# Attention scores of the second query tile from rounded halves, with four query buffers, three units of lead, and normalising by one scalar per row

## The chip, the cores and the metric

The kernel runs on one core of a Trainium2 chip. The metric is device time in microseconds of one execution. Each engine of the core has a program of its own, written by hand in one block per engine: TensorE (PE; its weight loads are PEld), VectorE (DVE), ScalarE (ACT), GpSimd (POOL), and SyncE (SP), which issues most of the transfers. They wait for each other by counting semaphores alone, and each engine works its instructions off in the order in which they are written.

## The reference

One adaptive-layernorm transformer layer in float32, for 16 batches of 256 tokens with 256 features:

```
mod = (silu(c) @ wmod).reshape(16, 6, 1, -1)         # sa, ca, ga, sb, cb, gb; |ga|, |gb| at least 0.25
h = layernorm(x) * (1 + ca) + sa
x = x + ga * attention(h)
h = layernorm(x) * (1 + cb) + sb
x = x + gb * ffn(h)

# attention: 16 heads, queries through a 192-wide bottleneck, keys and values from one 64-wide latent
q = rmsnorm(h @ wq_a.T, q_norm_w) @ wq_b.T           # per head 128 plain + 64 rotary columns
kv_c, k_pe = split(h @ wkv_a.T)                      # 64 latent + 64 rotary columns, shared by all heads
k_nope, v = split(rmsnorm(kv_c, kv_norm_w) @ wkv_b.T)
scores = einsum('bqhd,bkhd->bhqk', [q_nope, rope(q_pe)], [k_nope, rope(k_pe)]) * 192 ** -0.5
probs = softmax(where(causal, scores, lowest))
attn = einsum('bhqk,bkhd->bqhd', probs, v) @ wo.T
```

The feed-forward part selects the best 256 of each batch's 256 tokens by router score, that is all of them, and works on them with weights sigmoid(router) and a gelu of 1024 columns; the change does not touch it.

## The kernel before, in words

There are three stages: projections of all batches (to about 90 us), attention (to about 680 us), and the feed-forward part. Weights are folded so that a head's query is a vector of 64 latent and 64 rotary columns, which is scored against 64 latent and 64 rotary columns of the keys: the contraction over 128 partitions covers one head. Attention is a loop over 16 batches, each unrolled into 8 units `p` (`NP`); a unit is a pair of heads `j`. Batch 0 and batch 15 are written out, the others run in a loop on each engine. A running number `u = 8 b + p` counts units, and most semaphores count up to it.

For each unit TensorE does this, in its order: `scores`: for each head the first query tile of 128 rows against the first 128 keys (near, 128 columns), and the second tile against all 256 keys (far), in plain float32; `turn_probs`: six transposes of the normalised probabilities of the unit two earlier; `queries`: ten matmuls of 256 columns that make the queries of the unit two later, from operands that are split in a rounded part and the rounded rest (`q_hi`, `q_lo`; float32r), three products for one float32 product; and, once in four units, `weigh` (probabilities times latents) and parts of `project` (the output matrix, in the same three products, by the helper `three`).

A near or far score lands in `bank[1 + j]`. VectorE (`masked`, L916 and L918) adds the mask and takes the row minimum (scores are negated). ScalarE (`exps`) takes the exponential and the row sum. VectorE inverts the four row sums (`invert`, L944), one unit later. GpSimd (`normalise`, L1559) multiplies the probabilities by the inverse: one instruction for the near parts of both heads, 2 x 128 elements, and one for the far parts, 2 x 256, with the inverse broadcast along the row. Then come the transposes, and `keep_pt` copies them out (one head on VectorE, one on ScalarE).

The queries of a unit come out of `bank[0]`. VectorE (`rotate`) multiplies by the cosine and shuffles rows, GpSimd (`finish_rope`, L1544 to L1549) multiplies by the sine and adds, in three instructions that wait for each other, and ScalarE (`latent_rows`) copies the latent rows. All of it ends in `query`, which has two buffers. GpSimd's program for a unit is `finish_rope` of the next unit, then `normalise` of the one before, and once a batch `add_out` (L1587), the addition to the residual.

Two further names: `split_q` (L900, L904) takes the rounded query input from the exact one on VectorE once a batch, with both inputs in SBUF; `limited_gates` (L1522 to L1536) limits the gates in the first stage on GpSimd, with TENSOR_SCALAR instructions on 16 partitions.

## Time and profile before

| | |
|---|---|
| median of 3 runs | 882.83 us (882.65 to 883.41) |
| profiled execution | 883.48 us, span 881.7 us |
| TensorE busy in the span | 858.1 us, 97% |
| GpSimd, VectorE, ScalarE busy | 690.7, 630.6, 621.0 us |
| granted TensorE clock | 1.0 of full speed in every slice |
| largest groups | L1559 (normalise) 210.1 us, L1316 (exponentials) 226.1 us, L589 (scores) 108.6 and 104.7 us |

A share of busy time is an average over the three stages. Busy time of TensorE is the union of its matmuls, whose ends are modelled, so the chain that ended last and the distance from start to start say more than a matmul's duration.

### The profile page before, as it was taken

The numbers are of one execution on the slowest core, as the hardware profiler recorded it, in microseconds if no ns is written. First come the engines' busy times: TensorE is split into PE (matmuls) and PEld (weight loads), VectorE is DVE, ScalarE is ACT, GpSimd is POOL, SyncE is SP. The second block draws the span as 40 slices with busy tenths as digits, with TensorE's granted clock in tenths as the row PEclk, the third lists the DMA queues.
The fourth block names the chain that finished last, engine by engine and source line by source line (L and its number), as shares of the span: only waits on it lengthen the run. The fifth ranks groups of instructions, "written<-read, shape, count | busy, mean of one in ns | idle before, by whom it ended". The sixth has DMA issues, their size and how long they took to land.

```text
span 881.7 us, 23982 instructions
## 1 busy us (share of the span) xinstructions
PE 858.1 (97%) x6856; PEld 782.6 (89%) x6856; DVE 630.6 (72%) x2704; ACT 621.0 (70%) x2109; POOL 690.7 (78%) x890
## 2 busy tenths in 40 slices
PE   6999999999999999999999999999998999999997
PEld 4677789999899998999989999899987999999997
DVE  6887667676676766767667676676767787777875
ACT  3687778777777777777777777777766655566553
POOL 2888888888988889888898888988887276767663
PEclk9999999999999999999999999999999999999999
DMA  9801000000000000000000000000003012211111
GB/s 316 253 2 45 1 3 8 0 6 0 6 6 0 6 0 6 6 0 6 0 6 6 0 6 0 6 6 0 6 1 115 13 60 59 59 55 46 49 46 42
DMA packets 20159, 27.63 MB, mean 31 GB/s; under 512 B 2240, under 2 KB 16320, under 8 KB 19616
## 3 DMA queue, kind: packets, MB, share of 16 engines
q1 hardware_dynamic: 19040, 26.81, 9.6%
q10 hardware_dynamic: 1056, 0.41, 0.2%
q0 software_dynamic: 32, 0.03, 0.1%
q8 instruction: 14, 0.23, 0.1%
q14 instruction: 17, 0.14, 0.1%
HBM read 22.99 MB, written 4.26 MB: 31 GB/s over the span
## 4 chain that ended last, share of the span: by engine, by line
PE 88%; POOL 4%; DVE 4%; issue 1%; ACT 1%; ACTq 0%; POOLq 0%; DVEq 0%
PE bank L589 18%; PE bank L617 10%; PE bank L448 10%; PE bank L449 10%; PE bank L450 10%; PE bank L600 9%; PE bank L568 3%; PE bank L574 3%; PE bank L569 3%; PE bank L575 3%; PE bank L570 3%; PE bank L486 2%; POOL probs L1559 1%; PE bank L670 1%; POOL rms_r L1500 1%
## 5 line engine op out<-in xcount | busy, mean ns | idle before, releaser
L1559 POOL TENSOR_TENSOR probs<-probs,row_inv 128x256 f32<-128x256 f32 (+1 forms) x256 | 210.1, 842 | 30.2 <-DVE row_inv L944 22.3
L1316 ACT ACTIVATE probs<-scored,row_min 128x128 f32<-128x128 f32 (+1 forms) x512 | 226.1, 445 | 1.2
L1326 ACT ACTIVATE pt<-bank 128x384 f32<-128x384 f32 x128 | 63.1, 493 | 117.9 <-PE bank L600 117.9
L916 DVE CUSTOM_DVE_ANT_0 scored<-bank,mask_pad 128x128 f32<-128x128 f32 x256 | 73.4, 287 | 99.4 <-issue 88.8
L1547 POOL TENSOR_TENSOR query<-pe_rot,pe_cos 64x256 f32<-64x256 f32 x128 | 92.9, 726 | 31.9 <-ACT query L1306 26.6
L589 PE MATMUL bank<-key_t,query 128*128 (+2 forms) x512 | 108.6, 335 | 1.7 <-POOL query L1549 1.6
L918 DVE CUSTOM_DVE_ANT_0 scored<-bank,mask_pad 128x256 f32<-128x256 f32 x256 | 107.4, 420 | 0.0
L600 PE MATMUL bank<-ident,probs 128*128 128x128 f32 x768 | 105.7, 274 | 1.5 <-DVE pt L937 1.0
L600 PEld LDWEIGHTS bank<-ident,probs 128*128 128x128 f32 x768 | 90.2, 141 | 17.8 <-POOL probs L1559 5.9
L589 PE MATMUL bank<-key_sw,query 128*128 (+2 forms) x512 | 104.7, 327 | 0.0
L1549 POOL TENSOR_TENSOR query<-pe_rot,pe_cos 64x256 f32<-64x256 f32 x128 | 94.1, 735 | 10.1
L1544 POOL TENSOR_TENSOR pe_rot<-pe_rot,rope 128x256 f32<-128x256 f32 x128 | 94.1, 735 | 9.8 <-DVE pe_rot L929 7.2
L1316 ACT ACTIVATION_READ_ACCUMULATOR probs<-scored,row_min 128x1 f32 x512 | 96.8, 189 | 0.0
L617 PE MATMUL bank<-pt,lat_now 128*64 128x256 f32 (+1 forms) x1024 | 90.3, 329 | 0.0
L928 DVE TENSOR_TENSOR pe_cos<-bank,rope 128x256 f32<-128x256 f32 x128 | 54.4, 425 | 48.8 <-PE bank L575 34.5
L568 PE MATMUL bank<-q_hi,wq_hi 128*128 128x256 f32 x256 | 83.1, 324 | 1.7 <-ACT query L1306 1.7
L617 PEld LDWEIGHTS bank<-pt,lat_now 128*64 128x64 f32 x1024 | 64.1, 137 | 22.8
L589 PEld LDWEIGHTS bank<-key_sw,query 128*128 128x128 f32 x512 | 77.3, 191 | 6.6
L1048 DVE TENSOR_TENSOR act_lo<-act_full,act_hi 128x512 fp32r<-128x512 f32 x64 | 60.4, 946 | 22.0 <-ACT act_full L1440 21.6
L448 PE MATMUL bank<-wq_hl,act_hi 128*128 128x256 f32 x256 | 73.6, 288 | 2.6 <-DVE act_lo L1048 2.5
L589 PEld LDWEIGHTS bank<-key_t,query 128*128 128x128 f32 x512 | 67.5, 190 | 8.5 <-issue 5.3
L448 PE MATMUL bank<-wout_hi,o_hi 128*128 128x256 f32 x256 | 72.6, 284 | 1.6 <-DVE o_lo L948 1.6
(168 smaller groups left out, 2692.3 us busy)
## 6 DMA issues: line engine op xcount, KB each, us to landing
mod_h<-mod_rows SPq DMA_DIRECT2D x16, 256.0 KB, 3.5
out_x<-f_out SPq DMA_DIRECT2D x15, 256.0 KB, 2.2
x_sb<-in_L_attn_hidden_states SPq DMA_DIRECT2D x3, 1024.0 KB, 15.5
mod_g<-mod_rows SPq DMA_DIRECT2D x16, 128.0 KB, 2.9
gate_a<-mod_rows SPq DMA_DIRECT2D x16, 128.0 KB, 2.9
qn_t<-in_L_ffn_w SPq DMA_DIRECT2D x2, 1024.0 KB, 7.6
wqn_nat<-in_wqn_rows SPq DMA_DIRECT2D x1, 1536.0 KB, 14.5
wmod_late<-in_L_wmod SPq DMA_DIRECT2D x1, 1024.0 KB, 12.5
```

The costliest lines, as they stand in the source:

```text
L448: mm(out_ap, lh, rh, start=start, stop=False, **kw)
L449: mm(out_ap, ll, rh, start=False, stop=False, **kw)
L568: mm(dst[tile], wq_hi0[:, w[tile]], q_hi0[:, :], start=(tile == 0), stop=False, skip_group_check=True)
L589: last = mm(bank[1 + j][:, q0:q0 + n], query[:, p % 2, j * S + q0:j * S + q0 + P], key, start=(q0 == 0), stop=True, skip_group_check=True)
L600: last = nc.tensor.transpose(bank[3 + j][:, n * P:n * P + P], probs[:, p % 2, j, n * P:n * P + P], ident[:, :])
L617: last = mm(bank[5 + i // 2][64 * j:64 * j + 64, (i % 2) * S + S - n:(i % 2) * S + S], lat_now[:, k * KL:k * KL + KL], pt[:, i, j, c0:c0 + ...
L918: v.tensor_tensor_reduce(out=o[:, P:SCORE], in0=s[:, P:SCORE], in1=mask_pad[:, :], scale=-SCALE, scalar=3.0e38, op0=ALU.add, op1=ALU.min, ...
L1316: last = a(probs[:, p % 2, j, c], scored[:, p % 2, j, c], ACT.Exp, scale=-1.0, bias=row_min[:, p % 2, n:n + 1], accum_out=row_sum[:, p % 2 ...
L1544: g.tensor_tensor(pe_rot[:, p % 2, :], pe_rot[:, p % 2, :], rope[:, S:2 * S], ALU.mult).then_inc(pool_step, 1)
L1547: g.tensor_tensor(query[0:64, p % 2, S:2 * S], pe_rot[0:64, p % 2, :], pe_cos[0:64, p % 2, :], ALU.add).then_inc(pool_step, 1)
L1549: g.tensor_tensor(query[64:128, p % 2, 0:S], pe_rot[64:128, p % 2, :], pe_cos[64:128, p % 2, :], ALU.add).then_inc(a_query, 1)
L1559: last = g.tensor_tensor(part, part, inv[:, :, t:t + 1].broadcast_to([P, 2, n]), ALU.mult)
```

## The change

The far scores are no longer plain float32. ScalarE rounds the second tile of both heads' queries once a unit (`round_late`, to `late_hi`) and the keys once a batch (`round_key`, to `key_hi`), VectorE takes the rounded rest (`split_late`, `split_key`), and TensorE makes the far scores in the three products of `three` (`far_scores`). The near scores stay as they were (`near_scores`); the transposes stand between the two. `query` has four buffers: three in one tile, `query_3` in memory that `mod_g` uses later, whose first two loads therefore wait for the last score. Queries are made three units ahead in place of two, the rotation too, `finish_rope` and `latent_rows` two ahead in place of one. `invert` stands in the unit's own turn. GpSimd normalises first and finishes the rotary part after it, and the far probabilities are normalised head by head, with one scalar per row in place of the broadcast product.

```diff
-            def scores(b, p, first=False):
+            def near_scores(b, p, first=False):
...
                 for j in range(2):
                     if not first:
                         pe.wait_ge(a_masked, 2 * u - 1 + j)
-                    for q0, n in ((0, P), (P, S)):
-                        key = (key_t[:, bass.ds(b * S, n)], key_sw[:, bass.ds((b % 2) * S, n)])[j]
-                        last = mm(bank[1 + j][:, q0:q0 + n], query[:, p % 2, j * S + q0:j * S + q0 + P], key,
-                                  start=(q0 == 0), stop=True, skip_group_check=True)
+                    key = (key_t[:, bass.ds(b * S, P)], key_sw[:, bass.ds((b % 2) * S, P)])[j]
+                    mm(bank[1 + j][:, 0:P], query[p % 4][:, j * S:j * S + P], key, start=True, stop=True, skip_group_check=True)
+
+            def far_scores(b, p):
+
+                u = NP * b + p
+                pe.wait_ge(a_late, u + 1)
+                if p == 0:
+                    pe.wait_ge(k_split, 2 * (b + 1))
+                for j in range(2):
+                    cols = bass.ds((b % 2) * 2 * S + j * S, S)
+                    last = three(bank[1 + j][:, P:SCORE], (late_hi[:, p % 2, j, :], late_lo[:, p % 2, j, :]),
+                                 (key_hi[:, cols], key_lo[:, cols]), False, True, skip_group_check=True)
                     last.then_inc(a_score, 1)
...
+            def split_late(b, p):
 
                 u = NP * b + p
-                if not isinstance(b, int) or u >= 2:
+                dve.wait_ge(a_late_hi, u + 1)
+                src = query[p % 4].rearrange("p (j n) -> p j n", j=2)[:, :, P:S]
+                v.tensor_tensor(late_lo[:, p % 2, :, :], src, late_hi[:, p % 2, :, :].bitcast(F32), ALU.subtract).then_inc(a_late, 1)
...
+            def round_late(b, p):
+
+                u = NP * b + p
+                act.wait_ge(a_query, u + 1)
+                act.wait_ge(a_latq, u + 1)
+                if not isinstance(b, int) or u >= 2:
+                    act.wait_ge(a_score, 2 * (u - 1))
+                src = query[p % 4].rearrange("p (j n) -> p j n", j=2)[:, :, P:S]
+                a(late_hi[:, p % 2, :, :], src, ACT.Copy).then_inc(a_late_hi, 1)
...
                 inv = row_inv[:, p % 2, :].rearrange("p (h t) -> p h t", h=2)
-                for t, (c0, n) in enumerate(((0, P), (P, S))):
-                    part = probs[:, p % 2, :, c0:c0 + n]
-                    last = g.tensor_tensor(part, part, inv[:, :, t:t + 1].broadcast_to([P, 2, n]), ALU.mult)
+                near = probs[:, p % 2, :, 0:P]
+                g.tensor_tensor(near, near, inv[:, :, 0:1].broadcast_to([P, 2, P]), ALU.mult)
+                for j in range(2):
+                    far = probs[:, p % 2, j, P:SCORE]
+                    last = g.tensor_scalar(far, far, row_inv[:, p % 2, 2 * j + 1:2 * j + 2], None, ALU.mult)
                 last.then_inc(a_norm, 1)
```

On GpSimd, at the head of the batch loop, before: the rotary part of the next unit (L1544 to L1549), then the normalising of the unit before (L1559).

```order
L1544 TENSOR_TENSOR pe_rot<-pe_rot,rope 128x256
L1545 ISA
L1547 TENSOR_TENSOR query<-pe_rot,pe_cos 64x256
L1548 REGISTER_ALU
L1549 TENSOR_TENSOR query<-pe_rot,pe_cos 64x256
L1555 ISA
L1559 TENSOR_TENSOR probs<-probs,row_inv 128x2x128
L1559 TENSOR_TENSOR probs<-probs,row_inv 128x2x256
```

The same place now: one normalising instruction has become two, and they stand ahead of the rotary part, which is that of the unit two later. The sum for GpSimd rests on these rows.

```order
L1653 TENSOR_TENSOR probs<-probs,row_inv 128x2x128
L1656 TENSOR_SCALAR probs<-probs,row_inv 128x256 x2
L1637 ISA
L1638 TENSOR_TENSOR pe_rot<-pe_rot,rope 128x256
L1639 ISA
L1641 ISA
L1642 TENSOR_TENSOR query_n<-pe_rot,pe_cos 64x256
L1643 REGISTER_ALU
L1644 TENSOR_TENSOR query_n<-pe_rot,pe_cos 64x256
```

On VectorE, the end of the second unit of a batch (p = 1, with a weighing on TensorE) before: behind the two masked scores stand the inverse of the unit before, the copy of the transposes, and the rotation of the unit two later.

```order
L944 RECIPROCAL row_inv<-row_sum 128x4
L934 ISA
L937 COPY pt<-bank 128x384
L924 REGISTER_ALU
L926 REGISTER_ALU
L928 TENSOR_TENSOR pe_cos<-bank,rope 128x256
L929 STREAM_SHUFFLE pe_rot<-bank 128x256
```

And now: the copy of the transposes has gone ahead of the masked scores, the inverse is the unit's own, and the subtraction for the next unit's far scores (L950) and the one for half of the next batch's keys (L943) stand behind the rotation, which is that of the unit three later.

```order
L988 RECIPROCAL row_inv<-row_sum 128x4
L968 REGISTER_ALU
L970 REGISTER_ALU
L972 TENSOR_TENSOR pe_cos<-bank,rope 128x256
L973 STREAM_SHUFFLE pe_rot<-bank 128x256
L950 TENSOR_TENSOR late_lo<-query_n,late_hi 128x256
L940 ISA
L943 ISA x2
L943 TENSOR_TENSOR key_lo<-key_t,key_hi 128x256
```

## Rows read from the trace of the kernel before

**Rows 1.** Busy time by stretch: sum over 200 to 600 us, and means per 100 us

```profile
sum 400.00, PE 400.00 PEld 366.24 DVE 275.71 ACT 308.41 POOL 343.88; mean PE 100.00 PEld 91.56 DVE 68.93 ACT 77.10 POOL 85.97
```

**Rows 2.** Chain that ended last, 300 to 345 us: start, duration, what

```profile
301.29 1.31 PE bank L589 x8
302.60 0.66 PE bank L600 x6
303.25 0.12 PE bank L568
...
304.32 0.12 PE bank L575
...
312.23 2.75 PE bank L617 x32
...
330.64 2.75 PE bank L617 x32
```

**Rows 3.** Instructions of GpSimd in order of time, 654 to 661 us: start, duration

```profile
655.45 1.61 POOL L1559 TENSOR_TENSOR probs<-probs,row_inv 128x256 f32<-128x256 f32 x2
657.02 0.73 POOL L1544 TENSOR_TENSOR pe_rot<-pe_rot,rope 128x256 f32<-128x256 f32 x1
...
659.45 1.61 POOL L1559 TENSOR_TENSOR probs<-probs,row_inv 128x256 f32<-128x256 f32 x2
```

**Rows 4.** The same view, 670 to 672 us

```profile
669.55 1.04 POOL L1559 TENSOR_TENSOR probs<-probs,row_inv 128x512 f32<-128x512 f32 x1
670.55 1.28 POOL L1587 TENSOR_TENSOR x_sb<-x_sb,gated 128x512 f32<-128x512 f32 x1
671.90 0.71 POOL L1564 TENSOR_TENSOR f_rstd<-f_var,half_neg 128x2 f32<-128x2 f32 x1
```

**Rows 5.** List of waits, 200 to 640 us: us in total, times, longest

```profile
ACT pt L1326 <- PE bank L600: 84.2, 96, 1.3
...
POOL query L1547 <- ACT query L1306: 20.8, 48, 0.7
POOL probs L1559 <- DVE row_inv L944: 16.2, 35, 1.0
```

**Rows 6.** GpSimd's groups by shape, whole span: busy us, mean ns | idle before

```profile
L1559 POOL TENSOR_TENSOR probs<-probs,row_inv 128x256 f32<-128x256 f32 x128 | 78.8, 615 | 30.2 <-DVE row_inv L944 22.3 <-POOL query L1549 2.5
...
L1525 POOL TENSOR_SCALAR gate_abs<-mod_nat 16x512 f32<-16x512 f32 x1 | 1.5, 1492 | 0.0
...
L1527 POOL TENSOR_TENSOR gate_sign<-gate_sign,gate_abs 16x512 f32<-16x512 f32 x1 | 1.3, 1266 | 0.0
```

**Rows 7.** Instructions of GpSimd in order of time, 74.5 to 76.6 us

```profile
74.96 0.86 POOL L1535 TENSOR_SCALAR mod_out<-mod_nat 16x256 f32<-16x256 f32 x1
75.78 0.39 POOL L1536 COPY mod_out<-mod_nat 16x256 f32<-16x256 f32 x1
76.14 0.19 POOL L1497 TENSOR_TENSOR rms_var<-sumsq,rms_eps 128x4 f32<-128x4 f32 x1
```

**Rows 8.** Instructions of all engines in order of time, 400 to 409 us

```profile
400.15 1.61 POOL L1559 TENSOR_TENSOR probs<-probs,row_inv 128x256 f32<-128x256 f32 x2
...
404.06 0.28 PE L575 MATMUL bank<-q_lo,wq_hl 128*128 128x256 f32 x1
...
404.38 0.42 DVE L928 TENSOR_TENSOR pe_cos<-bank,rope 128x256 f32<-128x256 f32 x1 [0.34 <-PE bank L575]
404.46 0.42 ACT L1282 ACTIVATE q_hi<-qn_t 128x256 fp32r x1
404.56 1.81 POOL L1559 TENSOR_TENSOR probs<-probs,row_inv 128x256 f32<-128x256 f32 x2
...
405.07 0.41 DVE L900 TENSOR_TENSOR q_lo<-qn_t,q_hi 128x256 fp32r<-128x256 f32 x1
...
406.34 0.77 POOL L1544 TENSOR_TENSOR pe_rot<-pe_rot,rope 128x256 f32<-128x256 f32 x1
```

**Rows 9.** Instructions of GpSimd in order of time, 696 to 699 us

```profile
697.35 1.62 POOL L1571 TENSOR_TENSOR h_m<-h_n,mod_h 128x256 f32<-128x256 f32 x2 [4.08 <-DVE h_n L1026]
```

More of the change, by code:

```diff
@@ L177, in adaln_layer @@
         pt = sb("pt", [P, 4, 2, SCORE], F32, a_ctx)
-        query = sb("query", [P, 2, 2 * S], F32, a_ctx)
+        query_n = sb("query_n", [P, 3, 2 * S], F32, a_ctx)
+        query = [query_n[:, n, :] for n in range(3)] + [query_3[:, :]]
         pe_cos = sb("pe_cos", [P, 2, S], F32, a_ctx)
@@ L396, in _ @@
                 load_h(slot, slot)
-                load_g(slot, slot)
             sp.dma_start(gate_a[:, :], mod_rows[0:1, 0:D].broadcast_to([P, D])).then_inc(gate_loaded, 16)
@@ L408, in _ @@
             sp.dma_start(w2_nat.rearrange("p (k n) -> p k n", k=NF), w2.rearrange("(k p) n -> p k n", p=P)).then_inc(ld_ffn[1], 16)
+            sp.wait_ge(a_score, 2 * NP * B)
+            for slot in range(2):
+                load_g(slot, slot)
             def next_h(b, slot):
@@ L646, in attention @@
                 for p in range(NP):
-                    scores(b, p, first and p == 0)
+                    near_scores(b, p, first and p == 0)
                     if first and p == 0:
@@ L988, in attention @@
                         variance(1)
+                    if p in (4, 5) and not first:
+                        gate(b - 1, p - 4)
+                    if p in (1, 4) and not last:
+                        split_key(b + 1, p // 4)
+                    if p % 4 != 1:
+                        invert(b, p)
                     if last and p == NP - 1:
@@ L992, in attention @@
                         low_w(1)
-                    if p == 4 and not first:
-                        gate(b - 1, 0)
-                    if p == 5 and not last:
-                        split_q(b + 1, 0)
-                        split_q(b + 1, 1)
             def chain(b, n, ins):
@@ L1091, in _ @@
             rotate(0, 1)
+            for half in range(2):
+                split_key(0, half)
+            split_late(0, 0)
+            rotate(0, 2)
             base = step[0]
@@ L1358, in attention @@
                         keep_latent(b)
-                    if not first or p >= 2:
+                    if (not first or p >= 2) and p % 4 in (2, 3):
                         keep_pt(*before(b, p, 2))
@@ L1410, in _ @@
                     swap_key(0, b - 7)
+                if b == B - 2:
+                    for half in range(2):
+                        round_key(0, half)
+            round_late(0, 0)
             keep_q(B - 2)
             keep_latent(0)
+            latent_rows(0, 1)
             attention(0, first=True)
```

137 lines of the change are left out of this document (96 added, 41 removed).

## The prediction

> **What bounds the kernel now.** The table of busy time by stretch comes first: over 400 us of the attention stage TensorE is busy all of the time, GpSimd 86%, ScalarE 77%, VectorE 69% [rows 1]. The chain that ended last agrees. In its stretch around 300 us it holds TensorE alone, one matmul behind the other without a hole: eight score records 1.31 us, six transposes of probabilities 0.66, then query matmuls of 256 columns, ten starts from 303.25 to 304.32, so 0.119 us each [rows 2]. The weighing by the latents recurs at 312.23 and 330.64: four units (head pairs) take 18.41 us, a batch of eight 36.8, and sixteen batches 589 of the 882 us.
>
> The reader is to see a second engine close behind. From 655.45 to 659.45 GpSimd ran one unit without a pause (normalising, then three steps of the rotary part): 4.00 us, of which the two normalising instructions take 1.57 [rows 3]. Eight such units and the addition to the residual (670.55 to 671.90, 1.35 us [rows 4]) make 33.4 us of 36.8. What is left is the idle time that the list of waits names: for the copied query rows 20.8 us, for the inverted sums 16.2 [rows 5]. GpSimd may gain 3.4 us a batch before it sets the pace.
>
> **The change part by part.** *TensorE.* Scores of 384 columns in each of two heads cost 1.31 us; the 256 far columns are two thirds of that, 0.87 us a unit. In their place come six rounded matmuls of 256 columns; the query matmuls have the same shape and kind of operands, 0.119 us each, so 0.71. TensorE gets 0.16 us shorter a unit, over 128 units 20 us, if nothing else sets the pace. It then needs 35.5 us a batch. Third lead, four query buffers and near scores ahead of the transposes move matmuls and add none: nothing, as long as TensorE waits for none of them.
>
> *GpSimd.* The step that matters is in normalise. The broadcast multiplication of 2 x 256 elements takes 1.04 us, and 1.00 from its start to that of the instruction behind it (669.55 to 670.55 [rows 4]). It becomes two multiplications of 256 elements by one scalar per row. The trace has no such instruction on the attention path, but it has the same operation elsewhere: GpSimd's TENSOR_SCALAR on 256 elements with an immediate number took 0.86 us, and the next instruction started 0.82 us after it [rows 7]; on 512 elements it took 1.49 [rows 6]. It ran on 16 partitions; an element-wise product of 512 elements on 16 partitions took 1.27 us (L1527 [rows 6]), as the addition on 128 partitions did (1.28 [rows 4]), so the count of partitions does not explain it. Bounds for one scalar multiplication: below, the copy of 256 elements, 0.36 us from start to start [rows 7]; in the middle, the broadcast product of 256 elements, 615 ns [rows 6]; above, 0.86. I take 0.82, the row of the same operation and size: a scalar read from memory in place of a number in the instruction gives no reason to be cheaper, and no row has it with one.
>
> The Trainium skill sets another price. "GPSIMD Engine Reference", section 4.1 (engine selection), has element-wise work with one input run at about line rate on GpSimd and only that with two inputs about twice as slow. The copy follows the rule (0.39 us), the TENSOR_SCALAR rows do not (0.86). By the rule the two multiplications would cost about the copy's price and the sum would be that of the first rival below.
>
> So a unit on GpSimd: 4.00 - 1.00 + 2 x 0.82 = 4.64 us. Eight of them and the residual: 37.1 + 1.35 = 38.5 us a batch. That is over the 36.8 us that a batch takes now.
>
> *VectorE, and what it does to GpSimd.* It gets one subtraction of 256 elements a unit (split_late) and two a batch (split_key), both with two inputs in SBUF. The form exists: split_q's L900, 0.41 us. Ten of them bring VectorE from 25.4 us a batch (69% of 36.8) to 29.5: no bound. But such a row disturbs GpSimd. While L900 ran, normalising took 1.81 us in place of 1.61; the rotary step behind it, during L904's smaller ones, took 0.77 [rows 8] in place of 0.73 [rows 3]. Ten more a batch cost GpSimd between 0.04 and 0.20 us each; I take 0.12, the middle, since some meet a product of two inputs and some a multiplication by a scalar. That is 1.2 us. The split of q that is there already cost GpSimd idle time and now costs 0.24 us of its pace.
>
> *ScalarE.* Rounding adds ten copies a batch of the form of L1282, 0.42 us [rows 8]: from 28.4 us (77%) to 32.6. Below either pace; the work that hides it is the idle time at L1326, which waited 84 us for transposes in 96 units [rows 5]. Without that cover it would cost at most 0.4 us a unit.
>
> *Order and lead.* GpSimd normalises unit p-1 first and then finishes the rotary part of p+2 (it was p+1, then p-1); the inverse is computed in the unit's own turn, not in the next one. This takes away what GpSimd waits for now: a gain only while something else is slower. One new wait counts: far scores need split_late, which stands behind the rotation of the unit two later and so behind the query matmuls three ahead. Today the rotation starts 0.32 us after the start of the last query matmul (404.06 to 404.38) and takes 0.69 (to 405.07); with 0.41 for the split, the rounded rest is ready 1.42 us after that start, 1.30 after the matmul's slot of 0.12 [rows 8]. In the unit behind a weighing TensorE has only 0.44 us of near scores and 0.66 of transposes before it needs it: 0.20 us late, perhaps 0.30 with the signal, once in four units. Over 32 weighings 6 to 10 us, if TensorE sets the pace; nothing if GpSimd does.
>
> *SyncE.* The first two loads of mod_g go behind the last score, and the third load of mod_h is queued behind them. The scaling that reads that load runs at 697.35, well into the next stage, and waited 4 us for VectorE, not for a load [rows 9]: nothing.
>
> **Sum.** GpSimd's pace is 38.5 + 0.24 + 1.2 = 39.9 us a batch, against 36.8: 3.1 us more, sixteen times, 49 us. The profiled execution took 883.5 us itself (0.7 over the median of the runs shown, 882.8), its span 881.7. **Forecast: 933 us, slower.** With 0.04 us of disturbance a split it is 920, with 0.20 and 0.86 us a multiplication 955; own range 915 to 955. TensorE's 20 us are not seen, since it waits for normalised probabilities.
>
> **The rivals.** *1. The scalar multiplication runs like the copy, and TensorE stays the bound.* A unit on GpSimd is then 4.00 - 1.00 + 0.73 = 3.73 us, a batch 29.8 + 1.35 + 0.24 + 1.2 = 32.6, under TensorE's 35.5. The time is 883.5 - 20 = 863, or up to 873 with the new wait at the far scores. It decides below 0.55 us a multiplication: then 8 x (3.00 + 1.10) + 2.8 = 35.6, TensorE's own pace. For it: the copy's row and the broadcast product's 615 ns, just above that point. Against it: five rows of TENSOR_SCALAR, the four of 512 elements within 1.49 to 1.53 and the one of 256 at 0.86 (two of the five are shown). The rule of the Trainium skill quoted above is this rival. Chance 31%, range 862 to 878.
>
> *2. The price falls on the point where GpSimd's new pace is the old one.* 36.8 us a batch leave (36.8 - 2.8) / 8 = 4.25 us a unit, so 0.62 us a multiplication. Then nothing is gained and nothing lost: 882 to 885. Only the broadcast product's duration (615 ns) speaks for it, and its start-to-start is shorter than its duration, as with all rows here. Chance 5%.
>
> *3. It is not slower because the rounding doesn't do what it says,* that is, the six matmuls cost the four passes' time after all; with a fast multiplication that gives 883. The query rows at 0.119 us speak against it; I put it within the 5%.
>
> **How the numbers follow.** Chances: forecast 64%, first rival 31%, the two others 5%. A change under 0.2% (1.8 us) is about what a measurement of this kernel cannot tell from none. So faster 31%, same 5%, slower 64%. The range must reach into the first rival, which alone is more than 2 in 10: 862 to 955; own range of the forecast 915 to 955.
>
> **What would show it.** Right: GpSimd over 95% busy in the attention stage, TENSOR_SCALAR on the probabilities at 0.8 to 0.9 us, TensorE's transposes waiting for GpSimd in most units, batches of 39 to 41 us. The score part of TensorE is right if the far matmuls start 0.12 us apart. Wrong: scalar multiplications under 0.55 us; then TensorE is still busy all of the time, a batch takes 35.5 to 36.2 us, and the first matmul of the far scores waits for VectorE once in four units. A GpSimd row of 1.1 us or more would put the time above the range.

## The result and the profile after

The changed kernel takes **968.22 us** (median of 4 runs, 967.53 to 968.66), against 882.81 us (882.65 to 883.41) before: 1.0965 times as long, 95% interval 1.0946 to 1.0984. Direction and bound are the forecast's, the size is not: 933 us was forecast, and the range ended at 955.

The first view is the table of busy time by stretch for the changed kernel, the row that answers to [rows 1]. GpSimd has gone from 86% to 93%, TensorE from 100% to 90%, and the clock is full.

```profile
core 0: us, PE busy (x) PEld busy (x) DVE busy (x) ACT busy (x) POOL busy (x), PEclk, DMA share, GB/s
200.00:600.00 400.00, 360.13 (x3054) 326.61 (x3055) 288.16 (x1320) 307.37 (x1048) 371.70 (x469) 1.00 0.01 3
```

The chain that ended last, on the page of the changed kernel, was TensorE's before [rows 2]; now GpSimd leads it, with the new multiplication (L1656) at its head.

```profile
POOL 48%; PE 33%; issue 9%; DVE 5%; ACT 2%; POOLq 1%; ACTq 0%; DVEq 0%
POOL probs L1656 21%; PE bank L467 7%; POOL pe_rot L1638 7%; PE bank L468 7%; PE bank L469 7%; POOL query_n L1642 6%; POOL query_n L1644 6%; PE bank L646 3%; PE bank L505 2%; POOL x_sb L1684 2%; PE bank L629 2%; POOL query L1644 2%; POOL probs L1653 2%; POOL query L1642 2%; PE bank L608 1%
```

One unit of GpSimd in the changed kernel's timeline answers to [rows 3]. It runs from 404.73 to the next rotary product at 409.67, so 4.94 us without a pause, where it was 4.00. The two multiplications, 407.88 to 409.67, take 1.79; the broadcast product in their place took 1.00 [rows 4].

```profile
404.73 0.73 POOL L1638 TENSOR_TENSOR pe_rot<-pe_rot,rope 128x256 f32<-128x256 f32 x1
405.55 0.80 POOL L1642 TENSOR_TENSOR query_n<-pe_rot,pe_cos 64x256 f32<-64x256 f32 x1
406.42 0.79 POOL L1644 TENSOR_TENSOR query_n<-pe_rot,pe_cos 64x256 f32<-64x256 f32 x1
407.29 0.61 POOL L1653 TENSOR_TENSOR probs<-probs,row_inv 128x256 f32<-128x256 f32 x1
407.88 1.82 POOL L1656 TENSOR_SCALAR probs<-probs,row_inv 128x256 f32<-128x256 f32 x2
409.67 0.73 POOL L1638 TENSOR_TENSOR pe_rot<-pe_rot,rope 128x256 f32<-128x256 f32 x1
```

The list of waits of the changed kernel over 200 to 600 us answers to [rows 5] (engine and line, what it waited for, us, times, longest). ScalarE no longer waits at the transposed probabilities; it waits for GpSimd's queries, and TensorE's transposes wait for GpSimd's multiplications in three units of eight, not in most. The far scores (L467) wait for VectorE's rest once in four units, as forecast: 0.7 us at a time at the weight load (13.4 / 19), 0.47 at the matmul (8.9 / 19), where 0.2 to 0.3 was forecast.

```profile
DVE row_inv L988 <- ACT probs L1393: 55.4, 30, 2.8
ACT late_hi L1373 <- POOL query_n L1644: 54.7, 48, 2.6
...
PE bank L629 <- POOL probs L1656: 24.1, 29, 1.2
PEld bank L629 <- POOL probs L1656: 18.9, 19, 1.4
...
PEld bank L467 <- DVE late_lo L950: 13.4, 19, 1.0
...
PE bank L467 <- DVE late_lo L950: 8.9, 19, 0.7
```

From a weighing to the next but one, a batch, it is 41.83 us (median), against 36.83. Between the third and the 31st of the 32 weighings lie 587.69 us, against 516.88: 70.8 us more over 14 batches. The third one begins 9.1 us later (155.31 against 146.23), the last comes 24.26 us behind the 31st instead of 18.96, 5.3 more. These are the 85.2 us by which the span grew: from the start of the last weighing on both kernels take 199.7 us, within 0.1.

### The profile page after: what moved, and what is told of

It reads as the page before. It is cut to its first block, busy times and chain, and to the rows that moved or that the text cites. A ratio compares the mean times of both kernels' runs of the same rounds, so it can differ in the third digit from the quotient of the medians.

```text
span 966.9 us, 25569 instructions
## 1 busy us (share of the span) xinstructions
PE 872.7 (90%) x7112; PEld 793.3 (82%) x7112; DVE 712.5 (74%) x2864; ACT 683.1 (71%) x2269; POOL 806.4 (83%) x1018
## 4 chain that ended last, share of the span: by engine, by line
POOL 48%; PE 33%; issue 9%; DVE 5%; ACT 2%; POOLq 1%; ACTq 0%; DVEq 0%
POOL probs L1656 21%; PE bank L467 7%; POOL pe_rot L1638 7%; PE bank L468 7%; PE bank L469 7%; POOL query_n L1642 6%; POOL query_n L1644 6%; PE bank L646 3%; PE bank L505 2%; POOL x_sb L1684 2%; PE bank L629 2%; POOL query L1644 2%; POOL probs L1653 2%; POOL query L1642 2%; PE bank L608 1%
## 5 line engine op out<-in xcount | busy, mean ns | idle before, releaser
L1656 POOL TENSOR_SCALAR probs<-probs,row_inv 128x256 f32<-128x256 f32 x256 | 238.0, 941 | 0.0
L629 PEld LDWEIGHTS bank<-ident,probs 128*128 128x128 f32 x768 | 85.8, 141 | 51.9 <-POOL probs L1656 37.8
L981 DVE COPY pt<-bank 128x384 f32<-128x384 f32 x128 | 70.7, 552 | 47.8 <-PE bank L629 47.0
L1373 ACT ACTIVATE late_hi<-query_n 128x256 fp32r<-128x256 f32 x96 | 40.2, 419 | 89.0 <-POOL query_n L1644 88.6
L1653 POOL TENSOR_TENSOR probs<-probs,row_inv 128x256 f32<-128x256 f32 x128 | 80.4, 628 | 20.7 <-POOL query_n L1644 8.0
L467 PE MATMUL bank<-key_hi,late_hi 128*128 (+1 forms) x256 | 83.6, 327 | 15.2 <-DVE late_lo L950 15.1
L467 PE MATMUL bank<-wout_hi,o_hi 128*128 128x256 f32 x256 | 79.0, 309 | 15.3 <-DVE o_lo L992 14.7
L988 DVE RECIPROCAL row_inv<-row_sum 128x4 f32<-128x4 f32 x128 | 22.6, 177 | 91.2 <-ACT probs L1393 89.6
L1642 POOL TENSOR_TENSOR query_n<-pe_rot,pe_cos 64x256 f32<-64x256 f32 x96 | 75.5, 786 | 12.3 <-POOL pe_rot L1638 9.2
L587 PE MATMUL bank<-q_hi,wq_hi 128*128 128x256 f32 x256 | 75.9, 296 | 3.3 <-ACT query_n L1383 3.2
L1644 POOL TENSOR_TENSOR query_n<-pe_rot,pe_cos 64x256 f32<-64x256 f32 x96 | 71.1, 741 | 7.5
L467 PE MATMUL bank<-wq_hl,act_hi 128*128 128x256 f32 x256 | 73.6, 288 | 2.6 <-DVE act_lo L1099 2.5
```

The costliest lines, as they stand in the source:

```text
L467: mm(out_ap, lh, rh, start=start, stop=False, **kw)
L587: mm(dst[tile], wq_hi0[:, w[tile]], q_hi0[:, :], start=(tile == 0), stop=False, skip_group_check=True)
L629: last = nc.tensor.transpose(bank[3 + j][:, n * P:n * P + P], probs[:, p % 2, j, n * P:n * P + P], ident[:, :])
L1642: g.tensor_tensor(query[p % 4][0:64, S:2 * S], pe_rot[0:64, p % 2, :], pe_cos[0:64, p % 2, :], ALU.add).then_inc(pool_step, 1)
L1644: g.tensor_tensor(query[p % 4][64:128, 0:S], pe_rot[64:128, p % 2, :], pe_cos[64:128, p % 2, :], ALU.add).then_inc(a_query, 1)
L1653: g.tensor_tensor(near, near, inv[:, :, 0:1].broadcast_to([P, 2, P]), ALU.mult)
```

## The experiments

The table gives the times of this section's main kernels. The unit columns are the distance between starts of TensorE's near scores: the unit that holds a weighing, the one behind it, and the two others. Each is the median over 200 to 600 us, taken for either half of a batch and averaged, since the halves differ (in the changed kernel 7.38 and 6.51 us with the weighing). "Batch" is the median from a weighing to the next but one, "last half" the distance between the last two weighings.

| kernel | us | weighing | behind | third | fourth | batch | last half |
|---|---|---|---|---|---|---|---|
| before | 882.8 | 6.01 | 4.68 | 3.86 | 3.87 | 36.83 | 18.96 |
| changed | 968.2 | 6.95 | 5.48 | 4.21 | 4.28 | 41.83 | 24.26 |
| e1 broadcast product | 919.8 | 5.93 | 5.88 | 3.82 | 3.75 | 38.77 | 26.19 |
| e5 subtraction first | 905.1 | 5.93 | 5.26 | 3.84 | 3.82 | 37.71 | 26.24 |
| e6 unrounded far scores | 898.4 | 6.09 | 4.86 | 3.89 | 3.91 | 37.51 | 23.61 |
| e13 latent rows between | 893.8 | 5.94 | 4.88 | 3.86 | 3.75 | 36.85 | 25.40 |
| e14 the same, unrounded | 894.6 | 6.09 | 4.70 | 3.89 | 3.91 | 37.19 | 23.84 |
| e15 gating early | 892.0 | 5.93 | 4.88 | 3.85 | 3.75 | 36.82 | 25.54 |
| e16 rounding after | 883.2 | 5.93 | 4.68 | 3.84 | 3.77 | 36.44 | 22.65 |

### What the multiplication costs: e1, e2, e3

```diff
-                for j in range(2):
-                    far = probs[:, p % 2, j, P:SCORE]
-                    last = g.tensor_scalar(far, far, row_inv[:, p % 2, 2 * j + 1:2 * j + 2], None, ALU.mult)
+                far = probs[:, p % 2, :, P:SCORE]
+                last = g.tensor_tensor(far, far, inv[:, :, 1:2].broadcast_to([P, 2, S]), ALU.mult)
```

> The changed kernel with one part undone: the far probabilities are again normalised by one broadcast product of 2 x 256 elements. Theory (GpSimd sets the pace because of the two scalar multiplications): GpSimd's batch falls from 41.8 us by 8 x (1.80 - 1.00) to about 35.4 us, under or at TensorE's 35.5, so TensorE is the bound again and the time is 862 to 878 us, faster than before. Rival (the subtractions on VectorE with two inputs in SBUF and the new order on GpSimd are what slows it): the time stays above 890 us and GpSimd is busy over 92% of the attention stage.

Measured: **919.79 us** (918.07 to 920.6; ratio 1.0411, 1.0393 to 1.0428). The scalar costs 48 us, but without it the kernel is far from 863 to 873. The time is on the rival's side of 890, the rival's busy GpSimd is not there: no engine is full any more (TensorE 95%, ScalarE 85%, GpSimd 83%, VectorE 81% of 200 to 600 us).

The other half, the kernel before with the two multiplications alone:

> The kernel before with one part of the change alone: its far probabilities are normalised by two multiplications by a scalar per row. Theory: a GpSimd unit is 0.59 + 2 x 0.89 + 2.43 = 4.80 us, a batch 38.4 + 1.4 + 0.3 = 40.1 against 36.8, so about 883 + 16 x 3.3 = 935 us (925 to 945). Rival (the scalar form costs little and the rest of the change makes the time): under 895 us.

Measured: **939.06 us** (938.58 to 939.22; ratio 1.0624, 1.0606 to 1.0642), batch 40.33 us, as the theory has it. In its timeline a unit is 406.83 - 402.02 = 4.81 us, and the two multiplications take 406.83 - 405.04 = 1.79:

```profile
402.02 0.73 POOL L1544 TENSOR_TENSOR pe_rot<-pe_rot,rope 128x256 f32<-128x256 f32 x1 [0.17 <-POOL x_sb L1589]
...
404.45 0.61 POOL L1558 TENSOR_TENSOR probs<-probs,row_inv 128x256 f32<-128x256 f32 x1
405.04 1.83 POOL L1561 TENSOR_SCALAR probs<-probs,row_inv 128x256 f32<-128x256 f32 x2
406.83 0.73 POOL L1544 TENSOR_TENSOR pe_rot<-pe_rot,rope 128x256 f32<-128x256 f32 x1
```

The scalar alone makes 56 us, the rest alone 36 us, both 85 us: not the sum. GpSimd's longer unit partly hides the other loss (e7 below).

Third, the changed kernel with the constant 1/128 where the scalar of the row was read:

```diff
-                    last = g.tensor_scalar(far, far, row_inv[:, p % 2, 2 * j + 1:2 * j + 2], None, ALU.mult)
+                    last = g.tensor_scalar(far, far, 0.0078125, None, ALU.mult)
```

> The changed kernel with the scalar of the far multiplications as a number in the instruction (1/128) in place of one read per row; this leaves out the normalising of the far probabilities. Theory (reading the scalar per row costs the 0.07 us by which the multiplication is dearer than the row of before, 0.89 against 0.82 us from start to start): GpSimd's batch gets 1.1 us shorter, 950 us. Rival (the price is that of the operation at work in this place, with number or pointer): 0.89 us and 968 us.

Measured: **942.74 us** (941.74 to 944.54), 25 us less than the changed kernel where the theory has 18. In its group by form the operation takes 858 ns; in the changed kernel's it takes 938:

```profile
L1656 POOL TENSOR_SCALAR probs<-probs 128x256 f32<-128x256 f32 x160 | 134.7, 858 | 0.0
```

```profile
L1656 POOL TENSOR_SCALAR probs<-probs,row_inv 128x256 f32<-128x256 f32 x153 | 141.8, 938 | 0.0
```

From start to start it is 0.815 us with the number and 0.90 with the row's scalar (medians). The forecast's row was right to 0.01 us for the instruction with a number [rows 7], also on 128 partitions; reading a scalar for each row costs 0.08 us more. With e3's 25 of the 35 us missed this is the largest part of the miss.

### What VectorE and the added wait cost GpSimd: e4, e8

e4 replaces split_late's subtraction by writing zeros; e8 takes the wait for old scores, which VectorE's rotation implies already, from finish_rope:

```diff
-                src = query[p % 4].rearrange("p (j n) -> p j n", j=2)[:, :, P:S]
-                v.tensor_tensor(late_lo[:, p % 2, :, :], src, late_hi[:, p % 2, :, :].bitcast(F32), ALU.subtract).then_inc(a_late, 1)
+                v.memset(late_lo[:, p % 2, :, :].bitcast(F32), 0.0).then_inc(a_late, 1)
```

```diff
-                if not isinstance(b, int) or u >= 4:
-                    pool.wait_ge(a_score, 2 * (u - 3))
```

> The changed kernel with VectorE's subtraction for the second query tile (split_late) replaced by filling its result with zeros, in the same place and behind the same wait; this leaves out one of the three products of the far scores. Theory (a VectorE instruction with two inputs in SBUF takes GpSimd's reads away, 0.2 us or more each): a rotary part on GpSimd falls from 2.63 to about 2.45 us, a batch from 41.8 to about 40.0, the time to about 940 us. Rival (GpSimd's rotary steps got longer by the waits that the program has on its queue, and VectorE disturbs it little): over 960 us.

> Edit: the changed kernel without GpSimd's own wait for the scores of four units ago ahead of the first rotary addition (VectorE's rotation, for which the same block has waited already, comes after those scores were masked). GpSimd's slot from the rotary product to that addition is 0.89 us in the changed kernel (median) and 0.81 us in the kernel before with the two multiplications alone. Theory: the added wait costs 0.08 us in each of 128 units of an engine that sets the pace: 968 - 10, 955 to 962 us, slot back at 0.81. Rival: the longer slot is VectorE's work beside it: 965 to 970 us, slot unchanged.

Measured: e4 **960.79 us** (958.5 to 961.86), e8 **964.22 us** (963.63 to 964.52). e4 falls to its rival: GpSimd's batch is 0.46 us shorter without eight of the ten subtractions, and the rotary part keeps its length (2.62 us a unit, 2.63 in the changed kernel). In e8 the step from the product to the first addition falls from a median of 0.89 to 0.82 us, as here. But 4 of the 10 us expected came back: in the mean over all units that step lost 0.05 us, as it had not been long in every unit, and each multiplication grew by 0.01.

```profile
403.23 0.74 POOL L1638 TENSOR_TENSOR pe_rot<-pe_rot,rope 128x256 f32<-128x256 f32 x1
404.05 0.80 POOL L1640 TENSOR_TENSOR query_n<-pe_rot,pe_cos 64x256 f32<-64x256 f32 x1
```

### What stands behind the weighing: e5, e7, e9, e10

In e1 TensorE loses its time in one place: the unit behind a weighing takes 5.88 us, not 4.68 (6.35 in a batch's first half, where the subtraction takes 1.29, and 5.41 in its second, where it takes 0.88). The chain that ended last of e1 shows it at 306.75 (start us, us, what): the weighing ends, the queries three ahead follow, then the rotation that waits for them, then the subtraction queued behind the rotation, and TensorE's far scores last. The forecast counted this chain, with 1.42 us from the last query matmul's start; here it is 309.88 - 307.85 = 2.03 (that last matmul, a row which the chain merges, started at 307.85).

```profile
306.75 0.32 PE bank L587
307.89 0.12 PE bank L593
308.01 0.13 PE bank L594
308.25 0.36 DVE pe_cos L972
308.62 0.36 DVE pe_rot L973
308.98 0.86 DVE late_lo L950
309.88 0.39 PE bank L467
```

The subtraction takes 0.86 us where 0.41 was forecast. The rows of that tile in e1 (ns: shortest, median, longest) tell why:

```profile
L950 DVE TENSOR_TENSOR late_lo<-query_n,late_hi x63: 405/574/1295, 201.1 to 599.1; 128x256 fp32r<-128x256 f32 x63
```

Of all 83 subtractions (the other 20 read the fourth query buffer), the ten that ran with GpSimd idle took 404 ns (median), the fourteen beside its product of 512 elements and its rotary product 876. The forecast priced the encounter on GpSimd's side alone, from a row in which VectorE was first (L900 began at 405.07, GpSimd's product at 405.13 [rows 8]). The kernel before shows the other side too: of `split_q`'s two smaller subtractions the one that begins 0.17 us ahead of GpSimd's rotary product takes 0.35 us, the one that begins 0.19 behind its start 0.72, all eleven times between 200 and 600 us. In its timeline the two stand as one row:

```profile
406.17 1.09 DVE L904 TENSOR_TENSOR q_lo<-qn_t,q_hi 64x128 fp32r<-64x128 f32 x2 [0.69 <-ACT q_hi L1286]
```

The Trainium skill ("SBUF — State Buffer", section "Who interferes with whom") has a VectorE instruction with two inputs in SBUF contend with a GpSimd instruction that reads SBUF, and calls the ports that they share an exclusive lock. With GpSimd's products the rows agree: whether e1's subtraction begins 0.03 or 0.59 us behind the broadcast product, it ends 1.32 us after that product's start. Behind a scalar multiplication of the changed kernel the subtraction hardly waits: it took 411 to 560 ns. Begun ahead of one it holds it up as it holds up a product, by 0.24 us (1.14 from start to start).

In the changed kernel what the far scores behind a weighing wait goes with the order of arrival. In the first half of a batch the subtraction begins 0.06 us ahead of GpSimd's last addition and takes 0.41 us, the addition takes 0.93 in place of 0.73, and TensorE's matmuls wait 0.18 us. In the second half it begins 0.06 behind the addition, takes 0.95, and they wait 0.72:

```profile
642.47 0.41 DVE L950 TENSOR_TENSOR late_lo<-query_n,late_hi 128x256 fp32r<-128x256 f32 x1
...
662.36 0.95 DVE L950 TENSOR_TENSOR late_lo<-query_n,late_hi 128x256 fp32r<-128x256 f32 x1
```

e5 puts the subtraction ahead of the rotation, on e1; e7 does it in the changed kernel:

```diff
+                    if p % 4 == 1:
+                        split_late(b, p + 1)
                     if p + 3 < NP:
                         rotate(b, p + 3)
...
-                    if p + 1 < NP:
+                    if p % 4 == 1:
+                        pass
+                    elif p + 1 < NP:
                         split_late(b, p + 1)
```

> Edit: the changed kernel with the far probabilities normalised by one broadcast product (the kernel of 919.8 us), and in the two units of a batch that end in a weighing VectorE's subtraction for the next unit's rounded queries stands ahead of the rotation instead of behind it. Theory: the rotation waits for queries that TensorE makes only behind the weighing, and the subtraction behind the rotation makes the far scores of the next unit wait about 1.0 us after each weighing, so 32 weighings give back up to 33 us: 882 to 898 us. Rival: the pace is set by the loop of probabilities, reciprocals and normalising, and the wait only moves: above 910 us.

> Edit: the changed kernel as it is, scalar multiplications kept, with VectorE's subtraction ahead of the rotation in the two units that end in a weighing. Theory: two limits add up in the changed kernel, GpSimd's longer unit and the wait after the weighings, since GpSimd idles while the late far scores pass through: 935 to 950 us. Rival: GpSimd alone sets the changed kernel's pace and hides the wait: 960 to 970 us.

Measured: e5 **905.06 us** (903.65 to 906.93), e7 **966.15 us** (963.8 to 967.08). The wait is real, half its price came back (the unit fell to 5.26), and e5 landed between its two expectations. In e7 it is hidden: GpSimd sets the changed kernel's pace, as e7's rival has it and as the forecast did.

e9 attacks the same chain from TensorE's side, on e1: queries ahead of the weighing.

```diff
-                    if p % 4 == 1 and (not first or p >= 5):
-                        weigh(*group(b, p, 5))
                     if p + 3 < NP:
                         queries(b, p + 3)
                     elif not last:
                         queries(b + 1, p + 3 - NP)
+                    if p % 4 == 1 and (not first or p >= 5):
+                        weigh(*group(b, p, 5))
```

> Edit: the changed kernel with the broadcast product (919.8 us), and TensorE makes the queries three units ahead in front of the weighing instead of behind it; VectorE's order as changed. Theory: the 1.0 us that the far scores lack behind each weighing come from the rotation that waits for these queries; with the queries in front the rotation and the subtraction are done during the weighing: 885 to 905 us. Rival: the chain goes through the reciprocals that wait for the exponentials ahead of the rotation: above 912 us.

Measured: **955.52 us** (952.81 to 956.97), in the rival's range, but not by its chain. TensorE now waits ahead of the weighing, for ScalarE to empty the first bank and for VectorE's rest of q, and the weighing covers neither any more. From the list of waits of e9, and its stretches around one such place:

```profile
PE bank L587 <- ACT query L1383: 16.7, 19, 1.3
...
PE bank L593 <- DVE q_lo L935: 9.8, 10, 1.0
```

```profile
360.40:363.60 3.20, 2.17 (x12) 1.74 (x12) 2.12 (x7) 2.17 (x9) 2.96 (x5) 0.82 0.00 0
363.60:367.40 3.80, 3.80 (x33) 2.59 (x32) 1.56 (x5) 1.17 (x3) 3.41 (x5) 0.70 0.08 23
367.40:372.00 4.60, 4.60 (x40) 4.57 (x39) 3.37 (x16) 3.05 (x11) 1.28 (x1) 1.00 0.03 10
```

The third number from the right is the granted clock as a share of its upper level, 2.4 GHz. TensorE had been idle for 1.28 and then 0.98 us (359.17 to 360.45, and up to 362.41); at 0.82 and 0.70 it ran part of these stretches at the lower level, 1.2 GHz, and the weighing took 3.87 us (363.55 to 367.42), not 2.75. e10 adds e5's edit and e8's.

> Edit: broadcast product, VectorE's subtraction ahead of the rotation in the units with a weighing, TensorE's queries ahead of the weighing, and GpSimd without its wait for old scores. Theory: the waits behind the weighing are gone, TensorE sets the pace with its shorter far scores: 870 to 890 us, at or below the kernel before. Rival: the new order's other loop, probabilities to reciprocals to normalising to transposes, holds it at the level of the unrounded kernel in this order (898 us) or above.

Measured: **955.21 us** (954.23 to 956.95), again in the rival's range: the two edits change nothing in this.

### What the order costs by itself: e6, e12, e14

e6 is e1 with the far scores as one float32 matmul again, and without round_late, split_late, round_key and split_key:

```diff
-                pe.wait_ge(a_late, u + 1)
...
-                    last = three(bank[1 + j][:, P:SCORE], (late_hi[:, p % 2, j, :], late_lo[:, p % 2, j, :]),
-                                 (key_hi[:, cols], key_lo[:, cols]), False, True, skip_group_check=True)
+                    key = (key_t[:, bass.ds(b * S, S)], key_sw[:, bass.ds((b % 2) * S, S)])[j]
+                    last = mm(bank[1 + j][:, P:SCORE], query[p % 4][:, j * S + P:(j + 1) * S], key,
+                              start=False, stop=True, skip_group_check=True)
```

> Edit: the changed kernel's order, four query buffers and lead, with the broadcast product, but the far scores as one unrounded matmul again: no rounding on ScalarE, no subtraction for queries and keys on VectorE. Theory (the prediction's step that order and lead cost nothing, and that the rounding's own instructions and waits cost the 36 us): within 1% of the kernel before, 875 to 892 us. Rival: the new order itself costs, rounded or not: above 900 us.

Measured: **898.44 us** (896.99 to 899.24; ratio 1.0165, 1.0148 to 1.0182), between its two expectations. So 15 of e1's 36 us are the order's and the lead's, without any rounding: 0.68 us a batch, four fifths of it in the unit of the weighing and the one behind it, and 4.7 us in the last half batch. TensorE is busy all of e6's 200 to 600 us by the modelled ends, and still slower; the distances between starts show what the busy share hides.

e12 puts VectorE's reciprocals back into the next unit, and GpSimd's rotary part ahead of normalising, on e6:

```diff
-                        invert(b, p)
+                        pass
+                    if not first or p >= 1:
+                        invert(*before(b, p, 1))
...
-                    if not first or p >= 1:
-                        normalise(b, p - 1) if p else normalise(b - 1, NP - 1)
                     if p + 2 < NP:
                         finish_rope(b, p + 2)
                     elif not last:
                         finish_rope(b + 1, p + 2 - NP)
+                    if not first or p >= 1:
+                        normalise(b, p - 1) if p else normalise(b - 1, NP - 1)
```

> Edit: the kernel of 898.4 us (unrounded far scores in the changed order with the broadcast product), with the place of the reciprocals as before the change: VectorE takes a unit's reciprocals in the next unit behind its masking, and GpSimd finishes the rotation ahead of normalising. Theory: the 15 us that the new order costs without any rounding come from VectorE waiting for ScalarE's exponentials at the reciprocals (48.2 us of its waits), so 880 to 888 us. Rival: they come from the lead, the rotation behind the weighing that holds ScalarE's queue (47.6 us of its waits): 895 us or more.

Measured: **972.25 us** (971.8 to 974.16), in the rival's range, but for another reason. The transposes, which the new order has ahead of the far scores, now wait for normalising (34.2 us over 57 places). The early transposes need the early normalising; whether the reciprocals or GpSimd's order weigh more is not shown, as both were moved at once.

e14 moves ScalarE's latent rows in e6 as e13 does, below, and leaves out e8's wait:

> Edit: the kernel of 898.4 us (unrounded far scores in the changed order, broadcast product), with the same move of ScalarE's latent rows and without GpSimd's wait for old scores. Theory: the 15 us of the order are the rotation behind the weighing that holds ScalarE's queue: 882 to 888 us. Rival: they are VectorE's reciprocals that wait for the exponentials: 895 us or more.

Measured: **894.56 us** (893.0 to 895.0): 4 us back, the unit behind the weighing level with before (4.70). The theory held for this unit alone; 0.36 us a batch and the last half batch (4.9 us) remain.

### How far the rounded scores can be taken: e11, e13, e15, e16

All of these are on e5 without e8's wait, e15 on e13 and e16 on e15 besides; e17 is on the changed kernel. In the unit behind a weighing e11 moves ScalarE's latent_rows down to the exponentials:

> Edit: the kernel of 905.1 us (rounded far scores, broadcast product, VectorE's subtraction ahead of the rotation in the units with a weighing), and in the unit after a weighing ScalarE copies the latent rows of the late rotation behind its rounding and its copies, just ahead of the exponentials; GpSimd without its wait for old scores. Theory: ScalarE stands 1.4 us (30.0 us over 21 places) in front of the rotation that waits for the weighing, with the next unit's rounding and exponentials behind it in its queue; moved, about 1 us at each of 32 places comes back: 870 to 890 us. Rival: TensorE's queries then wait for the first bank instead, or the reciprocals hold the loop: 900 us or more.

Measured: **905.41 us** (904.18 to 905.79), as e5: TensorE's next queries then wait 0.52 us for these rows.

e13 puts them one copy earlier:

```diff
-                    if p + 2 < NP:
+                    if p % 4 == 2:
+                        pass
+                    elif p + 2 < NP:
                         latent_rows(b, p + 2)
...
                     if p % 4 in (2, 3) and (not first or p >= 6):
                         round_o(*group(b, p, 4 + p % 4), p % 4 - 2)
+                    if p % 4 == 2:
+                        if p + 2 < NP:
+                            latent_rows(b, p + 2)
+                        elif not last:
+                            latent_rows(b + 1, p + 2 - NP)
```

> Edit: the kernel of 905.1 us (rounded far scores, broadcast product, subtraction ahead of the rotation in the units with a weighing), and in the unit after a weighing ScalarE copies the late latent rows between its rounding of the output and its copy of the turned probabilities; GpSimd without its wait for old scores. In the run that put them one copy later, TensorE lost 0.52 us at the next queries in a unit of 5.20 us. Theory: without that wait the unit is 4.68 us as in the kernel before, and the others keep 5.93, 3.82 and 3.75, so four units are 18.2 us against 18.43: 870 to 882 us, below the kernel before. Rival: the delayed copy of the turned probabilities or the exponentials take the wait over: 895 us or more.

Measured: **893.75 us** (891.36 to 895.66). A batch is level with before (36.85); the rest is outside the batches, in the last half above all (6.4 us).

e15 tests SyncE's part in that: both gatings of the last batch in its fifth unit.

```diff
+                    if last and p == 4:
+                        gate(b - 1, 0)
+                        gate(b - 1, 1)
-                    if p in (4, 5) and not first:
+                    if p in (4, 5) and not first and not last:
                         gate(b - 1, p - 4)
```

> Edit: the kernel of 893.8 us, and in the last batch VectorE does both gatings in its fifth unit instead of one in the fifth and one at the end of the sixth, so that SyncE, which waits for the second ahead of its next loads, issues the next stage's weights sooner. In the kernel before they were issued as the last weighing but one began; here 6.9 us after it. Theory: the last half batch falls from 25.4 us to 19 to 20: 887 to 889 us. Rival: ScalarE waits for the work of that stage in any case, the gating only comes in between: 892 us or more.

> Edit: the changed kernel as it is, with both gatings of the last batch in the fifth unit. Theory: the weights' late issue is a cost of the changed kernel too (5.9 us behind the last weighing but one, last half batch 24.26 us against some 21): 962 to 965 us. Rival: GpSimd sets the pace to the end and hides it: 967 us or more.

Measured: e15 **892.01 us** (890.22 to 892.93), e17, the same in the changed kernel, **966.94 us** (966.1 to 967.53). The theory falls. SyncE issues the next stage's weights 5.5 us sooner, first row of e13, second of e15 (6.9 and 0.2 us behind the start of the last weighing but one); the last half batch stays at 25.5 us. The medians fall by 1 to 2 us, in e15 within the scatter of e13's runs.

```profile
671.48 0.40 SPq L422 DMA_DIRECT2D qn_t<-in_L_ffn_w  x1
```

```profile
666.01 0.40 SPq L422 DMA_DIRECT2D qn_t<-in_L_ffn_w  x1
```

e16 moves ScalarE's round_late, in the unit behind a weighing, behind round_o and latent_rows:

> Edit: the one before, and in the unit after a weighing ScalarE rounds the next unit's late queries behind its rounding of the output and its latent rows instead of ahead of them. Theory: ScalarE's wait for GpSimd's query (13.0 us over 22 places) no longer holds the latent rows, on which TensorE's queries wait, and the unit behind the weighing falls from 4.88 towards 4.68 us: 32 times up to 0.2 us, 6 us less than the one before, 880 to 884 us, level with the kernel before. Rival: the far scores of the next unit then wait for the rounding: no gain or a loss.

Measured: **883.24 us** (881.11 to 885.17, 11 runs), ratio to before 1.0002, 0.9993 to 1.0011: no difference that can be measured, 85 us below the change as made. Its list of waits has the wait for GpSimd's queries gone and the one at TensorE's queries down from 8.9 us over 22 places in e13 to this:

```profile
PEld bank L587 <- ACT query_n L1390: 2.9, 11, 0.3
```

The theory holds. A batch is 0.39 us shorter than before, and the last half batch 3.7 us longer. No version here beats the kernel before.

## Why the prediction was wrong

**Right: that GpSimd becomes the bound, and what TensorE does.** e7 shows it from one side, e1 and e2 from the other. The far matmuls start 0.12 us apart in the changed kernel:

```profile
401.36 0.28 PE L468 MATMUL bank<-key_hi,late_lo 128*128 x1
401.48 0.28 PE L469 MATMUL bank<-key_lo,late_hi 128*128 x1
401.60 0.28 PE L467 MATMUL bank<-key_hi,late_hi 128*128 x1
```

Where nothing waits, the last unit ahead of a batch's second weighing in e15, a unit is 3.70 us, 0.16 below before; 0.16 was forecast. SyncE's loads cost nothing, as forecast. VectorE and ScalarE work 30.1 and 32.1 us a batch, forecast 29.5 and 32.6. Two of the signs fell short: GpSimd is busy 93%, not over 95, and the transposes wait for it in three units of eight, not in most. The first rival, a multiplication at the copy's price, is out: its start-to-start is 0.90 us. The rule of the Trainium skill behind that rival ("GPSIMD Engine Reference", section 4.1) does not hold in these rows.

**The step that failed: GpSimd's pace of 39.9 us a batch.** From start to start (means over some 77 units) the changed kernel's GpSimd takes 0.61 + 2 x 0.911 + 0.87 + 0.85 + 0.91 = 5.06 us a unit; eight and the residual, 1.38, make 41.9. (The upper end of the range was short by its own terms, too: with 0.20 us a split and 0.86 a multiplication they add up to 957 us, not 955.) The terms:

- *"I take 0.82"* for the multiplication was 0.911, sixteen times a batch: 1.46 us. The forecast saw that no row had a scalar read from memory and took the row with a number; e3 prices the difference.
- *"Ten more a batch cost GpSimd between 0.04 and 0.20 us each"*: 1.2 us forecast, and 0.24 for the split of q; e4 gives 0.46 for eight, 0.06 each, within the bounds.
- The rotary part, taken over at 2.43 us from [rows 3], grew by 0.20 us a unit, 1.6 a batch, VectorE's disturbance included. e8 gives 0.05 us of each unit to the added wait. Another 0.04 is the turn of GpSimd's loop, which the new order leaves in its way: once a batch normalising starts 0.41 us behind the addition's end in place of 0.08, and in that gap the trace has the loop's branch (L1729). [Rows 3] could not show it, as they stand in the last batch, which is written out. The rest was not singled out.

```profile
424.29 0.61 POOL L1653 TENSOR_TENSOR probs<-probs,row_inv 128x256 f32<-128x256 f32 x1 [0.41 <-POOL query_n L1644]
```

- The near product went from 0.57 to 0.61, 0.3 us a batch, the residual from 1.35 to 1.38.

Less the 1.44 us that the forecast had set aside for VectorE these are 2.0 us a batch, 27 of the 35 us missed over the 14 batches between the third and the 31st weighing, and 31 over all sixteen.

**The other step that failed: order and lead "move matmuls and add none: nothing".** The parts of the attention stage outside these 14 batches, two batches' worth, cost 14.4 us more than before (9.1 at the start, 5.3 in the last half batch) where the sum had 6.2. At the measured pace two batches make 10.1; about 4 us are left. The first near scores start 3.3 us later than before (89.76 against 86.50), before GpSimd has normalised anything. The last half is 5.3 us longer, but in e2, with the old order and the same multiplications, 1.7 (20.67). It is longer in all kernels of the new order that stand in the table, rounded or not; e15 and e17 leave SyncE's loads at most 1 to 2 us of it, and the rest stays open. In the batches the order is hidden behind GpSimd, but the first rival's 863 to 873 rested on it too: e1 and e6 show that 36 and 15 us would have been lost there. The far wait behind a weighing was forecast at 0.2 to 0.3 us and is 0.65 in the chain above; in the changed kernel it is 0.18 where VectorE's subtraction comes ahead of GpSimd, 0.72 where it comes behind and takes twice its row.

## What to carry to other kernels

An instruction's price is that of its exact form: a row of the same operation and size with a constant says what the operation costs, not what it costs with an operand per row, and an engine that is busy 86% of the stage has no room for the difference. Before calling a new order free, follow each new consumer back through every in-order queue behind a blocked instruction: here moving three steps in two queues (VectorE's subtraction, ScalarE's latent rows and its rounding), each in one unit of four, was worth 35 of the 37 us between e1 and e16. And when a limit is removed, measure what stands behind it; the gain that TensorE was to have was paid for by waits that GpSimd's pace hides in the changed kernel.

## What the runs showed of the hardware

- GpSimd's multiplication of 256 float32 elements by a scalar: 0.815 us from start to start with a number, 0.90 with a scalar per row; the broadcast product of 512 elements 1.00 (e1). Two scalar multiplications are dearer than one product with two inputs of twice the size.
- VectorE's subtraction of 256 elements with two inputs takes 404 ns beside an idle GpSimd, 876 beside its products and up to 1295 (e1). Begun 0.06 us ahead of a GpSimd addition it takes 0.41 us and the addition 0.93; begun 0.06 behind, it takes 0.95 and the addition 0.72 (changed kernel). Beside the scalar multiplications it takes 411 to 560 ns.
- TensorE idle for 1.28 and 0.98 us ahead of a weighing lost clock in the weighing itself: 0.70 of 2.4 GHz granted over 363.6 to 367.4, so part of it at 1.2 GHz (e9).
